# Score units in pairs behind the value units of a windowed attention on eight cores

## The edit

A new function says which score units are issued behind value unit u of step i, and TensorE and ScalarE both go by it. Before, units 0 and 1 of the next step stood at the start of a step, and units 2, 3 and 4 one by one behind value units 1, 2 and 3. After, in the middle quarters (steps 8 to 23) two score units, six and seven ahead of n, stand behind each value unit with odd n = 5i + u. In the other quarters units 2 and 3 of the next step stand together behind value unit 1, unit 4 behind value unit 3, and units 0 and 1 of the step after that behind the global values at the end of the step. The matmuls themselves, the buffers and the waits of each unit stay as they were.

```diff
+def score_units(i, u):
+
+    n = 5 * i + u
+    if 8 <= i < 24:
+        return (n + 6, n + 7) if n % 2 else ()
+    return {1: (n + 6, n + 7), 3: (n + 6,), 4: (n + 6, n + 7)}.get(u, ())
...
+        def scores_behind(i, u):
+            for n in score_units(i, u):
+                if n < 5 * NSTEP:
+                    scores(n // 5, n % 5)
+
         for i in range(NSTEP):
             c, p = i // 8, i % 8
             mid, end = first_half_at(i)
-            if 0 < i < NSTEP - 1:
-                scores(i + 1, 0)
-                scores(i + 1, 1)
             if c < 3:
                 queries(c + 1, p)
             if mid is not None:
                 project(mid, 0)
-            pv(i, 0)
-            pv(i, 1)
-            if global_keys_at(i) is not None:
-                global_keys(*global_keys_at(i))
-            if i + 1 < NSTEP:
-                scores(i + 1, 2)
-            pv(i, 2)
-            if i + 1 < NSTEP:
-                scores(i + 1, 3)
-            pv(i, 3)
-            if i + 1 < NSTEP:
-                scores(i + 1, 4)
-            pv(i, 4)
+            for u in range(5):
+                pv(i, u)
+                if u == 1 and global_keys_at(i) is not None:
+                    global_keys(*global_keys_at(i))
+                if u < 4:
+                    scores_behind(i, u)
             pv_globals(i)
+            scores_behind(i, 4)
...
-            if i + 1 < NSTEP:
-                score_exp(i + 1, 0)
-            if i + 1 < NSTEP:
-                score_exp(i + 1, 1)
+            behind = score_units(i - 1, 4) if i > 0 else (5, 6)
+            for n in (*behind, *score_units(i, 0)):
+                if n < 5 * NSTEP:
+                    score_exp(n // 5, n % 5)
             if global_keys_at(i) is not None:
                 global_key_exp(*global_keys_at(i))
-            if i + 1 < NSTEP:
-                for u in range(2, 5):
-                    score_exp(i + 1, u)
+            for u in range(1, 4):
+                for n in score_units(i, u):
+                    if n < 5 * NSTEP:
+                        score_exp(n // 5, n % 5)
```

More of the change, by code:

```diff
@@ L174, in global_keys_at @@
     return (i // 8, 1) if i % 8 == 0 and i > 0 else None
+def score_units(i, u):
[3 more added lines that the diff above has]
+    return {1: (n + 6, n + 7), 3: (n + 6,), 4: (n + 6, n + 7)}.get(u, ())
+assert [n for i in range(NSTEP) for u in range(5) for n in score_units(i, u)] == list(range(7, 5 * NSTEP + 7))
 def work_turns():
```

## The program it belongs to

```python
B, L, D = (2, 2048, 1024)
H, G, Hd = (16, 4, 64)
WIN = 256
...
q, k = _rope(q, sin, cos), _rope(k, sin, cos)
k = jnp.repeat(k, HPG, axis=1); v = jnp.repeat(v, HPG, axis=1)
win = jnp.abs(idx[:, None] - idx[None, :]) <= WIN
mask = win | isg[:, None] | isg[None, :]
scores = jnp.einsum('bhld,bhsd->bhls', q, k) * scale + addm[None, None]
probs = jax.nn.softmax(scores, axis=-1)
out = jnp.einsum('bhls,bhsd->bhld', probs, v)
return out.transpose(0, 2, 1, 3).reshape(b, l, d) @ Wo + bo
...
x = _layernorm(x + attn(x))        # x: (8, 2048, 1024)
x = _layernorm(x + ffn(x))         # top 2 of 8 experts of 1024 x 1024
```

## Baseline

| what | value |
|---|---|
| time, median of the runs | 555.97 us |
| the profiled execution's own time | 556.17 us |
| its span, slowest core (core 1) | 554.4 us |
| TensorE busy in the span | 472.5 us (85%) |
| ScalarE busy | 277.5 us (50%) |
| GpSimd busy | 261.8 us (47%) |
| VectorE busy | 337.7 us (61%) |
| 180 to 220 us (second quarter): TensorE busy | 39.35 us of 40, granted clock 1.00 |
| 180 to 220 us: ScalarE busy | 27.25 us of 40 |

### Its profile

One profiled execution on the slowest core, in us unless ns is written; L12 is line 12 of the kernel. 1 busy time (PEld: TensorE's weight loads), 2 busy tenths in 40 slices (PEclk: granted clock), 3 DMA queues, 4 the chain that ended last, 5 costly groups with the idle time before them and its releaser, 6 DMA issues.

```text
span 554.4 us, 10003 instructions; the slowest of 8 cores (547.2 to 554.4 us)
## 1 busy us (share of the span) xinstructions
PE 472.5 (85%) x3677; PEld 223.5 (40%) x3677; DVE 337.7 (61%) x706; ACT 277.5 (50%) x391; POOL 261.8 (47%) x289
## 2 busy tenths in 40 slices
PE   0579989999999999999999996236999999999940
PEld 0234554333444444444333343123555555555520
DVE  7178777666466775677645459781111467667694
ACT  0003427987767767677778823100222254445562
POOL 2401105668766776676767853004223445555320
PEclk9979999999999999999999999556999999999985
DMA  8699940885948594709448259927545688988774
GB/s 133 122 166 187 181 142 2 114 115 93 141 91 152 98 175 75 188 20 124 143 80 240 82 179 284 343 87 234 184 135 170 180 249 273 272 271 264 224 248 150
DMA packets 22726, 91.61 MB, mean 165 GB/s; under 512 B 3280, under 2 KB 3668, under 8 KB 20376
## 3 DMA queue, kind: packets, MB, share of 16 engines
q0 software_dynamic: 7984, 44.87, 43.6%
q1 hardware_dynamic: 12968, 39.81, 20.7%
q10 hardware_dynamic: 1728, 6.29, 3.6%
HBM read 94.38 MB, written 35.39 MB: 234 GB/s over the span
## 4 chain that ended last, share of the span: by engine, by line
PE 73%; DVE 11%; DMA 7%; ACT 5%; issue 2%; POOL 0%; SPq 0%; POOLq 0%
PE mp L990 23%; PE wb L681 10%; PE wb L756 7%; PE sp L707 7%; PE pv L721 7%; PE pv L724 5%; ACT ES L1011 4%; PE mp_t L973 3%; DMA RT<-rope 3%; DMA XB<-xfm 2%; PE wb L665 2%; PE pv L737 2%; PE wb L745 1%; PE mp L900 1%; PE wt L765 1%
## 5 line engine op out<-in xcount | busy, mean ns | idle before, releaser
L595 POOL TENSOR_TENSOR ES<-ES,CB 128x256 bf16<-128x256 bf16 (+1 forms) x160 | 137.4, 875 | 123.1 <-ACT ES L1011 122.9
L1011 ACT ACTIVATE ES<-sp 128x1024 bf16<-128x1024 f32 (+2 forms) x160 | 142.8, 961 | 43.9 <-PE sp L707 43.9
L990 PE MATMUL mp<-EW,XGT 128*128 x624 | 142.3, 382 | 0.0
L1102 ACT CAST YB<-mp 128x1024 bf16<-128x1024 f32 x39 | 39.5, 1012 | 117.9 <-PE mp L990 117.9
L990 PEld LDWEIGHTS mp<-EW,XGT 128*128 128x128 bf16 x624 | 59.8, 98 | 65.9 <-issue 2.0
L615 POOL DMA_INDIRECT XG<-x1s,RI x39 | 37.0, 949 | 92.8 <-PE mp_t L973 52.4
L1587 DVE COPY XGT<-mp_t 128x1024 bf16<-128x1024 bf16 x39 | 27.0, 691 | 79.0 <-PE mp_t L973 79.0
L721 PE MATMUL pv<-ES,VB 128*64 128x512 bf16 (+2 forms) x448 | 68.8, 320 | 0.0
L724 PE MATMUL pv<-ES,CB 128*64 128x512 bf16 (+2 forms) x448 | 65.6, 307 | 0.0
L681 PE MATMUL wb<-XB,WQ 128*128 128x512 bf16 x256 | 59.7, 380 | 1.4 <-DVE VB L1223 1.4
L707 PE MATMUL sp<-QP,KB 64*128 64x512 bf16 (+2 forms) x448 | 54.6, 310 | 1.1 <-ACT ES L1011 0.3
(11 more groups left out here) (196 smaller groups left out, 605.6 us busy)
## 6 DMA issues: line engine op xcount, KB each, us to landing
ewb<-ewt POOLq DMA_DIRECT2D x6, 2048.0 KB, 19.7
EW<-ewb SPq DMA_DIRECT2D x6, 2048.0 KB, 16.7
ys<-YB SPq DMA_DIRECT2D x39, 256.0 KB, 4.2
XR<-xstd SPq DMA_DIRECT2D x16, 512.0 KB, 6.5
out<-ZA ACTq DMA_DIRECT2D x12, 512.0 KB, 5.5
XB<-xfm POOLq DMA_DIRECT2D x4, 1024.0 KB, 19.8
x1s<-AT SPq DMA_DIRECT2D x16, 256.0 KB, 10.0
EW<-ewt POOLq DMA_DIRECT2D x2, 2048.0 KB, 17.1
```

The lines of the kernel that those rows point to most:

```text
L595: e.tensor_tensor(v, v, m, ALU.mult).then_inc(s_mask, 1)
L990: i = e.matmul(mp[a % 2][:, 512 * half:512 * (half + 1)], XGT[a % 2][:, 128 * ci:128 * (ci + 1)], EW[:, DynSlice(v + (1024 * ci + 512 * ha ...
L1011: e.activation(dst, src, AF.Exp, scale=0.125).then_inc(s_sr[n % 2], 1)
L1102: e.copy(YB[a % 2][:], mp[a % 2][:]).then_inc(s_yr, 1)
```

## Forecast, written ahead of the run

TensorE was taken to bound the attention stage. To 556 us came 5.5 for the middle quarters' waits net of saved changes and 1.2 for the last quarter: about 562.5 us, range 552 to 570.

## Timing with the edit

Change in run time: +0.71%.

| | before | after |
|---|---|---|
| time, median | 555.87 us | 560.68 us |
| ratio | | 1.0071, 95% interval 1.0045 to 1.0097 |

The kernel is slower: the medians differ by 4.8 us. One of the four runs of the kernel before was a slow one (580.92 us), and the ratio goes by the fast runs alone. It stands for 3.9 us (0.0071 times 555.87), its interval for 2.5 to 5.4 us. The prediction had 562.5 us.

What follows compares the result with a forecast made beforehand.

Steps and rivals of the forecast that it cites:

- the term of the last quarter: Last quarter: a wait of about 0.4 us against 0.2 us saved, a loss of 1 to 1.5 us in all.
- The main cause: Middle quarters: TensorE waits 0.65 us for the second score buffer, twice in two steps, 1.3 us in all.
- ScalarE's load: Rival from the experiments, no chance given: it limits the middle quarters in any order; half exponentials would win over 4 us.
- The saving: Middle quarters: 8 groups become 5 in two steps, each group saved worth about 0.2 us, 0.6 us per two steps.
- The net of the middle quarters: Waits of 1.3 us against 0.6 us saved in two steps: about 0.35 us lost per step, 5.5 us over 16.
- The first quarter: First quarter: ScalarE sets the pace with its three exponentials, so the 0.2 us gained turns into waiting.
- Late masks: Rival from the experiments, no chance given: late GpSimd masks hold the value units; short masks would win 3 us or more.
- pairs cost by themselves: Rival from the experiments, no chance given: paired score units cost wherever they stand; pairs further apart would take 559 us or more.

## Afterwards

### Why the prediction was right, and where its terms were off

The kernel went from 555.87 to 560.68 us (ratio 1.0071, 1.0045 to 1.0097); forecast were 562.5 us, in a range of 552 to 570. The direction and the main mechanism held; the term of the last quarter had the wrong sign. By the lengths of the steps the loss is 3.5 us where the terms of the forecast came to 6.7, and 2.5 of the 3.2 us between them lie in the last quarter.

**The main cause, right.** In the middle quarters TensorE asks for the second score buffer before ScalarE has read it. A pair of score units takes TensorE 0.54 us, but ScalarE starts 0.43 us after the pair began and needs 0.95 us per exponential, so the second buffer is free 2.3 us after the pair began. With only two value units between two pairs, TensorE asks for it after 1.75 us and waits 0.68 us (second unit issued at 193.77 instead of 193.09); 0.65 us had been forecast. This happens twice in two steps and shows in steps 8 to 23, which take 145.51 us instead of 140.36. With the exponentials of steps 10 to 23 cut to half their columns and all matmuls left as they were, two steps took 1.35 us less, which is the two waits, and the kernel took 551.12 us beside 556.28 for the kernel before. The same cut in the old order gained nothing (555.91 us), so it is the wait that the new order makes and not ScalarE's load. With the middle quarters alone put back to the old order steps 8 to 23 took 140.50 us and the kernel 555.58.

**The saving, right in kind, a little small in size.** Each score group fewer was to save about 0.2 us, 0.6 us in two steps. Measured without the waits (half exponentials in both orders) it is 0.78 us in two steps (17.00 against 16.22). The forecast counted one way in and one way out for every group alike, about 0.1 us each. But a group behind the global values pays no way in of its own: 0.34 us pass from the start of the global values to the score group after (203.29 to 203.63), and before the change the same 0.34 us passed to the gate that stood there (201.88 to 202.22). Three ways in and out and this one way in come to seven, 0.11 us each. With pairs in all quarters but a single unit between them, one group fewer in a step and one behind the global values, three ways, 0.34 us were saved in a step: 0.38 us of wait and a step 0.04 us longer. No run tests this count by itself. That a change between differently cut matmuls costs time at all fits what the Trainium skill says in "TensorEngine Tiling (Array Packing)", section "Key Properties": "Changing tiling mode (not just tile) drains the TensorE". The trace agrees in that the gap comes at changes between score, value and full matmuls, about 0.1 us each; that it is a drain no run here shows.

**The net of the middle quarters** was forecast at 5.5 us and is 5.15. A plain pair of steps loses 1.36 - 0.78 = 0.58 us (measured 0.02 + 0.56). Steps with the global keys deviate: the odd ones (13 and 21) are 0.53 us shorter than before, since the keys' matmuls stand between two pairs and cover the wait, and the even ones behind them (14 and 22) are 0.89 us longer, as the pair behind the global values waits there too (0.34 us: second unit 0.55 us behind the first, 185.72 and 186.27, instead of 0.21). Steps 8 and 16 are 0.97 and 1.06 us longer, more than the 0.56 of a plain even step; the last section has most of the reason for step 16, and for step 8 it stays open.

**The last quarter, wrong.** There the forecast had a wait of 0.4 us per step against 0.2 us saved, 1 to 1.5 us of loss. In fact a step takes 0.22 to 0.23 us less than before (6.29 instead of 6.52, 6.04 instead of 6.27) and steps 24 to 31 take 1.30 us less. The failed step is the wait, put at 0.4 us on top of what TensorE waits anyway. Measured, the waits of a step add up to 0.23 us in either order, so the new order adds none and the saved group counts in full.

Before the change TensorE already waits in these steps. No queries are computed here, so ScalarE's five exponentials follow one another without a break (4.05 us from 293.87 on), and the last score unit of a step finds its buffer taken. Timelines of TensorE and ScalarE before, core 3:

```profile
295.59 0.33 PE L724 MATMUL pv<-ES,CB 128*64 128x384 bf16 x2
295.87 0.34 PE L707 MATMUL sp<-QP,KB 64*128 64x384 bf16 x2
...
296.32 0.33 PE L724 MATMUL pv<-ES,CB 128*64 128x384 bf16 x2
296.79 0.28 PE L707 MATMUL sp<-QP,KB 64*128 64x256 bf16 x2
```

```profile
293.87 4.05 ACT L1011 ACTIVATE ES<-sp 128x1024 bf16<-128x1024 f32 x5 [1.31 <-PE sp L707]
```

From the start of such value matmuls to a score unit that waits for nothing it is 0.26 us (108.55 to 108.81, first quarter of the same core). Here it is 0.28 and 0.47: waits of 0.02 and 0.21 us. The timeline of TensorE after, core 1, shows the single unit at 295.35 and the pair that was to wait at 296.24:

```profile
293.84 0.55 PE L718 MATMUL sp<-QP,KB 64*128 64x128 bf16 x6
...
294.94 0.33 PE L735 MATMUL pv<-ES,CB 128*64 128x384 bf16 x2
295.35 0.28 PE L718 MATMUL sp<-QP,KB 64*128 64x256 bf16 x2
...
296.24 0.69 PE L718 MATMUL sp<-QP,KB 64*128 64x512 bf16 x4
296.86 0.62 PE L776 MATMUL wt<-CB,AT 128*128 128x128 bf16 x8
```

and the timeline of ScalarE beside it:

```profile
294.27 2.21 ACT L1018 ACTIVATE ES<-sp 128x1024 bf16<-128x1024 f32 x3 [0.43 <-PE sp L718]
```

The single unit waits 0.15 us (0.41 instead of 0.26). The pair takes 0.62 us (296.24 to 296.86) instead of 0.54 and waits 0.08. Two of the three units are smaller in the last quarter, and the three exponentials take 2.21 us, not the 2.9 of three full ones. They end at 296.48, while TensorE asks for the second buffer at 296.45, 2.6 us after the first pair began. The forecast had thus carried over a wait that belongs to full units (with this same order in the middle quarters, where all units are full, it was 0.38 us), and had left out the wait that the kernel before has.

**The first quarter, nearly right.** No gain was forecast, because ScalarE sets the pace; 0.32 us came over seven steps, 0.07 in a plain one. Here the pair behind the global values waits about 0.16 us (0.70 to 0.71 us instead of 0.54 to 0.55), which eats most of the 0.23 us that a saved group is worth.

**The rivals.** Late masks are not the cause: with the masks of steps 9 to 23 cut to a quarter of their columns the plain steps kept their lengths (8.64 and 8.93 us), only step 16 was 0.47 us shorter, and the kernel took 559.21 us. Nor do pairs cost by themselves: with pairs in all quarters but a single unit between them (units 2+3, then 4, then 0+1) the kernel took 554.43 us beside 555.40, with one wait of 0.38 us per step and plain steps of the middle quarters 0.04 us longer than before.

### What to carry to other kernels

In this kernel two engines share a double buffer, and gathering the producer's units into larger groups saved its switches but put two demands close together. Compare, for each pair of demands of the same buffer, how long the producer's stream between them is with how long the reader takes from the first unit on; the average load of the reader (here 50% of the span) did not show it. Do this for the order before the change too: what it waits already is no cost of the new one. A regrouping pays where the work between two groups outlasts the reader, so put long foreign work (projections, global values) behind a pair; and a group that stands at a place where the matmul shape changes anyway cost only one change here.

### What the runs showed of the hardware that was not expected

VectorE's normalising operation (one tensor of f32 in SBUF, 1024 columns, to bf16) takes 0.80 us in most steps of the kernel before but up to 2.40 us in the new order. The instructions of that line on core 3, 150 to 290 us; the columns are ns shortest/median/longest. Before:

```profile
L1362 DVE TENSOR_SCALAR AT<-XP,RL x9: 802/804/1018, 150.3 to 287.6; 128x1024 bf16<-128x1024 f32 x9
```

after:

```profile
L1370 DVE TENSOR_SCALAR AT<-XP,RL x8: 890/1208/2404, 154.1 to 279.4; 128x1024 bf16<-128x1024 f32 x8
```

and with the short masks:

```profile
L1371 DVE TENSOR_SCALAR AT<-XP,RL x8: 804/804/894, 149.8 to 274.7; 128x1024 bf16<-128x1024 f32 x8
```

With GpSimd's masks cut, the operation is short again, though the order is the new one. So it is held up by masks that run beside it, and the new order makes them meet. The longest case after, on core 3, VectorE and then GpSimd:

```profile
189.95 2.40 DVE L1370 TENSOR_SCALAR AT<-XP,RL 128x1024 bf16<-128x1024 f32 x1
```

```profile
190.50 1.30 POOL L606 TENSOR_TENSOR ES<-ES,CB 128x256 bf16<-128x256 bf16 x2
```

The two masks end at 191.80 and the operation at 192.35, 0.55 us later. All eight operations of the line after end 0.54 to 0.56 us after the end of a mask. The Trainium skill, "SBUF — State Buffer", section "SBUF: two separate sides", says that VectorE in a two-port mode and GpSimd take a shared pair of ports by an exclusive lock, and that the other one blocks for the whole instruction. The runs agree in that the operation takes 0.80 us without a mask beside it and 2.40 with masks ahead of it; that it runs in a two-port mode no run here shows.

It costs time only where TensorE waits for VectorE. In step 16 the global keys wait for the roped queries, and the normalising operation stands ahead of the roping. It takes 1.27 us after and 0.80 with short masks; TensorE stands idle for 0.98 and 0.51 us ahead of the keys, and the step takes 11.11 and 10.64 us. Elsewhere the plain steps keep their lengths with the short masks, so there the longer operation is hidden.
